# Attention block on eight cores: the row of maxima of units 1 to 3 by two DMAs and a ScalarE copy instead of a TensorE product

## The chip, the cores and the metric

The kernel runs on one Trainium2 chip, with the same program on all 8 cores and one image of the batch on each. The metric is the device time in microseconds of the slowest core. The engines are called by the names of the profile: PE is TensorE (PEld its weight loads), DVE is VectorE, ACT is ScalarE, POOL is GpSimd, SP is SyncE, which here only issues DMAs.

## The reference

For each image, x is 2048 tokens (32 by 64) of 512 features:

```
q = x @ wq + bq            # 2048 x 64
k = x @ wk + bk            # 2048 x 64
v = x @ wv + bv            # 2048 x 512
attn = softmax(q @ k.T)    # over the keys
out = (attn @ v) @ wo + bo + x
```

All is float32.

## The kernel before

The kernel multiplies wv by wo once, so that v already holds the output projection. Each float32 operand of a product is split into a high part (type fp32r) and a low rest, and a product is made as two or three matmuls. The queries are worked on in 4 units of 512 (`u` from 0 to 3, `LAST` = 3), and each unit goes over the 16 tiles of 128 keys (`m` or `t` from 0 to 15). Scores are kept transposed: keys on the partitions, the 512 queries of the unit along the free dimension.

Per key tile the work is this. PE makes the scores in `s_ps` (`scores`, L767 and L768). ACT copies them into a ring in SBUF (`keep_scores`, L433). DVE takes the running maximum over the tiles (`top_scores`, L549). When the row of maxima over all keys is known, DVE adds its negative to the kept scores (`less_max`, L584, out of the PSUM bank `row_ps`), ACT takes the exponential twice, as a high part and in full (`exps`, L441 and L442), DVE makes the low rest (`prob_low`, L591) and sums the probabilities (`add_keys`, L605), and PE weighs v with them into the four banks `o_ps` (`weigh_high` L780 and L781, `weigh_low` L786), 12 matmuls per tile. At the end of a unit DVE sums the key sums over the partitions (`block_sums`, `invert_sums`) and `finish` (L639) scales each of the four `o_ps` banks, adds the residual, and so frees the bank for the next unit (`s_o_free`). The banks are four, one set, so the next unit's first weighing into a bank waits for it.

The units overlap: while PE weighs unit u, tiles 0 to 9 also make the scores of unit u + 1 (`SCORES_P2`). Each engine works through a list that is written out by hand. In step m, DVE does `less_max` of tile m + 3, then `prob_low` and `add_keys` of tile m + 2; ACT does `exps` of tile m + 2. Tiles are numbered through (`n` = 16 u + m), so `less_max(16)`, the first that reads the row of unit 1, is done in step 13 of unit 0.

The row of maxima has to lie on all 128 partitions. `block_max` (step 9, `BLOCKS_AT`) transposes the running maximum in blocks of 32 and reduces it, and `spread_max` (step 10, `QUERY_AT`) reduces the rest to `neg_f`, a tile of 32 partitions by 16 (L564): query 32 f + i stands at partition i, column f. The remaining three operations of `spread_max` split `neg_f` into a high part and a rest (L567, L569) and lay them out against a diagonal (`neg_spread`, L572). `spread_row` on PE (step 12, `ROW_AT`) multiplies that by ones, which leaves the row on all partitions in `row_ps` (L774). `s_turn` counts these steps, 9 per unit (`TURNS`).

SP's list in this part is one output store of 1 MB per unit after `finish` (L337) and a load of 1 MB of x after the store of units 0 and 1 (L340). GpSimd's DMA (L382) adds the bias to that load. The same `spread_max` and `spread_row` also serve unit 0 (`FIRST`), ahead of the loop.

Of the kernel before, what the change touches and what calls it, by code (L numbers as in the profile page):

```python
# [28 lines left out]
def attention_block(nc, x, xT, wkq, bkq_dram, wvT, bv, wo, bo, out):  # L29


    fp32 = mybir.dt.float32
# [4 lines left out]
    P = 128  # L37
# [5 lines left out]
    CH = 512  # L43
    NU = N // CH
    TPU = CH // P
    LAST = NU - 1
# [4 lines left out]
    BK = 32  # L51
    NB = CH // BK
    SLOTS = 3
    TURNS = 9
# [16 lines left out]
    FIRST = 0  # L71
# [16 lines left out]
    BLOCKS_AT = 9  # L88
    QUERY_AT = 10
    ROW_AT = 12  # L90

    with ExitStack() as ctx:
        def sb(name, shape, dt):
            return ctx.enter_context(nc.sbuf_tensor(name, shape, dt))
# [4 lines left out]
        def sem(name):  # L99
            return ctx.enter_context(nc.semaphore(name))  # L100
# [24 lines left out]
        neg_row = sb("neg_row", [P, CH], fp32)  # L125
# [9 lines left out]
        neg_f = sb("neg_f", [BK, NB], fp32)  # L135
# [45 lines left out]
        sum_ps = pb("sum_ps")  # L181
        kq_ps = [max_ps, sum_ps]
        row_ps = [max_ps, sum_ps]

        def xt_src(c):

            if c % SLOTS == 0:
                return xt_in[:, :, :]
            at = NT + (c % SLOTS - 1) * TPX
            return ring[:, at:at + TPX, :].rearrange("p a (b n) -> p (a b) n", n=XC)  # L190
# [47 lines left out]
        s_key_max = sem("s_key_max")  # L238
        s_turn = sem("s_turn")
        s_row_ps = sem("s_row_ps")  # L240

        s_less = sem("s_less")
        s_prob_hi = sem("s_prob_hi")
# [39 lines left out]
            return u * SUMS  # L283

        def turns(u):
            return u * TURNS

        def frees(u):
            return KT + TPU + u * TPU
# [13 lines left out]
        @block.sync  # L303
        def _(sp):
            def load_xT(c):

                if c >= SLOTS:
                    sp.wait_ge(s_xt_lo, 2 * (c - SLOTS) + 2)
                sp.dma_start(xt_src(c), xT_v[c]).then_inc(s_xt_in[c % SLOTS], 16)

            def xnat_unit(c):
                return xnat[:, c % 2 * TPU:(c % 2 + 1) * TPU, :]


            sp.dma_start(w_in[:, 1, :], wo[0:P, :]).then_inc(s_wo_in[0], 16)
            sp.dma_start(w_in[:, 0, 0:HEAD], wvT[0:P, 0:HEAD]).then_inc(s_wv_head, 16)
            sp.dma_start(w_in[:, 0, HEAD:D], wvT[0:P, HEAD:D]).then_inc(s_wv_in[0], 16)
            for k in range(1, KT):
                sp.dma_start(w_in[:, 2 * k, :], wvT[k * P:(k + 1) * P, :]).then_inc(s_wv_in[k], 16)
                sp.dma_start(w_in[:, 2 * k + 1, :], wo[k * P:(k + 1) * P, :]).then_inc(s_wo_in[k], 16)  # L320
            sp.dma_start(wkq_in, wkq.rearrange("(t p) r -> p t r", p=P)).then_inc(s_wkq_in, 16)
            for h in range(2):
                ks = slice(h * KH, (h + 1) * KH)
                sp.dma_start(xt_src(0)[:, ks, :], xT_v[0, :, ks, :]).then_inc(s_xt_head if h == 0 else s_xt_in[0], 16)
            load_xT(1)
            sp.dma_start(bkq[:, :], bkq_dram.rearrange("(r a) -> r a", a=1)).then_inc(s_bkq_in, 16)
            sp.dma_start(bv_col[:, :], bv).then_inc(s_b_in, 16)
            sp.dma_start(bo_row, bo.rearrange("(a n) -> a n", a=1)).then_inc(s_b_in, 16)
            for c in range(2, NX):
                load_xT(c)  # L330
                if 3 <= c < 5:
                    sp.dma_start(xnat_unit(c - 3), x_v[c - 3]).then_inc(s_x_in[c - 3], 16)


            for c in range(LAST):
                sp.wait_ge(s_o_free, frees(c + 1))
                sp.dma_start(out_v[c], xnat_unit(c)).then_inc(s_stored[c], 16)  # L337
                if c + 2 < NU:
                    sp.wait_ge(s_stored[c], 16)
                    sp.dma_start(xnat_unit(c + 2), x_v[c + 2]).then_inc(s_x_in[c + 2], 16)  # L340

            for j in range(TPU - 1):
                sp.wait_ge(s_o_free, frees(LAST) + j + 1)
                sp.dma_start(out_v[LAST, :, j, :], unit_tile(LAST, j)).then_inc(s_stored[LAST], 16)
            for h in range(2):
                cols = slice(h * D // 2, (h + 1) * D // 2)
                sp.wait_ge(s_o_free, frees(LAST) + TPU + h)
                sp.dma_start(out_v[LAST, :, TPU - 1, cols],
                             unit_tile(LAST, TPU - 1)[:, cols]).then_inc(s_stored[LAST], 16)
            for c in range(NU):  # L350
                sp.wait_ge(s_stored[c], 16 if c < LAST else 16 * (TPU + 1))
# [36 lines left out]
        def _(act):  # L388
# [36 lines left out]
            def keep_scores(u, k, t):  # L425

                if u > 0 and t < LATE:
                    act.wait_ge(s_less, tiles(u - 1) + t + 1)
                if u == FIRST and t % 2 == 1 and t < 2 * KT:

                    act.wait_ge(s_bias_part, max(1, t - 1))
                act.wait_ge(s_s_ps, tiles(u) + k + 1)
                nc.scalar.copy(place(u, t), s_ps[k % 2][:, :]).then_inc(s_kept, 1)  # L433
# [38 lines left out]
            for u in range(NU):  # L472
                for m in range(NT):
                    ahead = tiles(u) + m + DEPTH - 1

                    if ahead < NU * NT and m > 0:
                        exps(ahead)
                    if u < LAST:
                        for t in SCORES_P2[m]:
                            keep_scores(u + 1, ORDER_P2.index(t), t)  # L480
                    if m == 0:
                        exps(ahead)

        @block.vector
        def _(dve):
# [75 lines left out]
            def spread_max(u):  # L561

                dve.wait_ge(s_turn, turns(u) + 5)
                nc.vector.tensor_reduce(neg_f[:, :], block_top[0:BK, :, :].rearrange("p a f -> p f a"), AX.X,  # L564
                                        ALU.max, negate=True).then_inc(s_turn, 1)
                dve.wait_ge(s_turn, turns(u) + 6)
                nc.vector.tensor_copy(neg_parts[0:BK, :], neg_f[:, :]).then_inc(s_turn, 1)  # L567
                dve.wait_ge(s_turn, turns(u) + 7)
                nc.vector.tensor_tensor(neg_parts[BK:2 * BK, :], neg_f[:, :], read(neg_parts[0:BK, :]),  # L569
                                        ALU.subtract).then_inc(s_turn, 1)  # L570
                dve.wait_ge(s_turn, turns(u) + 8)
                nc.vector.tensor_tensor(  # L572
                    neg_spread, read(neg_parts[:, :]).rearrange("p (f a) -> p f a", a=1).to_broadcast([P, NB, BK]),
                    own[:, :].rearrange("p (a i) -> p a i", a=1).to_broadcast([P, NB, BK]),
                    ALU.mult).then_inc(s_turn, 1)
# [108 lines left out]
            for u in range(NU):  # L684
                for m in range(NT):
                    n = tiles(u) + m
# [24 lines left out]
        def _(pe):  # L711
# [59 lines left out]
            def spread_row(u):  # L771

                pe.wait_ge(s_turn, turns(u) + TURNS)
                nc.tensor.matmul(row_ps[u % 2][:, :], ones_r[:, :].to_broadcast([P, P]),  # L774
                                 neg_spread.rearrange("p f i -> p (f i)"), start=True, stop=True).then_inc(s_row_ps, 1)
# [79 lines left out]
            for u in range(NU):  # L855

                together = NT - 1 if u < LAST else APART
                if u == LAST:
                    pe.wait_ge(s_kept, NU * NT)
                for m in range(together):  # L860
                    ahead = SCORES_P2[m] if u < LAST else ()

                    for t in ahead[:-1] if m == 0 else ahead:
                        scores(u + 1, ORDER_P2.index(t), t)
                    if u < LAST and m == ROW_AT:
                        spread_row(u + 1)
                    pe.wait_ge(s_prob_hi, tiles(u) + m + 1)
                    for j in range(TPU):
                        if m == 0:
                            pe.wait_ge(s_o_free, frees(u) - TPU + j + 1)  # L870
                        weigh_high(u, m, j, o_parts(u, j))
                        if m == 0 and j == 0 and ahead:
                            scores(u + 1, ORDER_P2.index(ahead[-1]), ahead[-1])
                    pe.wait_ge(s_prob_lo, tiles(u) + m + 1)
                    for j in range(TPU):
                        mm = weigh_low(u, m, j, o_parts(u, j))
                    mm.then_inc(s_weighed, 1)
                for j in range(TPU):
                    for part in o_parts(u, j):
                        for m in range(together, NT):  # L880
                            mm = weigh(u, m, j, [part])
                        mm.then_inc(s_o_ps, 1)
# [39 lines left out]
```

## Time and profile before

| | |
|---|---|
| time, median of 3 runs | 284.26 us (283.91 to 305.57) |
| the profiled execution's time | 284.4 us |
| its span on the slowest core | 282.6 us (cores 280.8 to 282.6) |
| busy: PE, DVE, ACT, POOL | 277.6, 228.9, 140.2, 15.4 us |
| granted TensorE clock, mean of each core | 0.999 to 1.000 |
| DMA, moved by core 0 | 19.37 MB, mean 69 GB/s |

The span goes from the first to the last instruction of the slowest core; the time of the execution holds 1.8 us more. Busy times are sums over the instructions of an engine. Matmuls are pipelined, so one of 0.39 us starts 0.23 us after the one before it, and that step is what it adds to the length of PE's work.

### The profile page before, as it was taken

Reading aid. Unit: us, or ns where it says so; the run is one execution under the profiler, and the core shown is the slowest. Engines: PE = TensorE matmul, PEld = TensorE weight load, DVE = VectorE, ACT = ScalarE, POOL = GpSimd, SP = SyncE. Lnnn points to the kernel's source line nnn. Section 1 sums busy time; section 2 is a strip of 40 time slices with the busy share of each in tenths; the row PEclk is TensorE's granted clock in tenths of the full one; section 3 lists DMA queues with packets and bytes.
Section 4 is the critical chain, followed back from the end, with each engine's and each line's share of the span. In section 5 each row is a group of like instructions: output and inputs, shape, how many; then the busy total and the mean of one; then the engine's idle time right before and its main releaser. Section 6 shows DMA issues by size and latency. Waiting matters only on the chain.

```text
span 282.6 us, 3637 instructions; the slowest of 8 cores (280.8 to 282.6 us)
## 1 busy us (share of the span) xinstructions
PE 277.6 (98%) x1265; PEld 231.0 (82%) x1265; DVE 228.9 (81%) x405; ACT 140.2 (50%) x251; POOL 15.4 (5%) x20
## 2 busy tenths in 40 slices
PE   6999999999999999999999999999999999999995
PEld 6788888888888888888888888888888887888885
DVE  3566568685779999999998899999988999999812
ACT  3576475655367555534755544365555343566100
POOL 1000660300000000000010000001000000000000
PEclk9999999999999999999999999999999999999999
DMA  7849802880000000000456000035700003000022
GB/s 143 293 131 308 278 1 77 150 150 0 2 0 0 0 2 1 0 0 0 158 177 115 2 0 0 0 148 170 131 0 2 0 1 148 3 0 0 0 77 74
DMA packets 7268, 19.37 MB, mean 69 GB/s; under 512 B 849, under 2 KB 1873, under 8 KB 6354
## 3 DMA queue, kind: packets, MB, share of 16 engines
q1 hardware_dynamic: 5138, 14.95, 16.2%
q0 software_dynamic: 2112, 4.19, 8.7%
q8 instruction: 10, 0.16, 0.2%
q14 instruction: 8, 0.07, 0.1%
HBM read 10.75 MB, written 4.19 MB: 53 GB/s over the span
## 4 chain that ended last, share of the span: by engine, by line
PE 97%; DMA 1%; DVE 0%; SPq 0%; issue 0%
PE o_ps L780 20%; PE o_ps L786 20%; PE o_ps L781 20%; PE o_ps L714 6%; PE o_ps L715 6%; PE o_ps L716 6%; PE s_ps L767 5%; PE s_ps L768 5%; DMA ring<-in_wvT_dram 1%; PE o_ps L801 1%; PE s_ps L786 1%; PE s_ps L781 1%; PE s_ps L780 1%; PE max_ps L716 1%; PE max_ps L714 1%; PE max_ps L715 1%
## 5 line engine op out<-in xcount | busy, mean ns | idle before, releaser
L780 PE MATMUL o_ps<-v_hi,prob_hi 128*128 128x512 f32 (+1 forms) x144 | 55.9, 388 | 0.0
L781 PE MATMUL o_ps<-v_lo,prob_hi 128*128 128x512 f32 (+1 forms) x144 | 55.5, 386 | 0.0
L441 ACT ACTIVATE prob_hi<-prob 128x512 fp32r<-128x512 f32 x36 | 22.8, 633 | 47.5 <-PE o_ps L786 35.1
L549 DVE TENSOR_TENSOR key_max<-ring,key_max 128x512 f32<-128x512 f32 x56 | 38.5, 688 | 2.2
L786 PE MATMUL o_ps<-v_hi,prob_lo 128*128 128x512 f32 (+1 forms) x144 | 39.1, 386 | 0.0
L433 ACT COPY ring<-s_ps 128x512 f32<-128x512 f32 x64 | 34.9, 580 | 4.8 <-PE s_ps L768 4.8
L780 PEld LDWEIGHTS o_ps<-v_hi,prob_hi 128*128 128x128 f32 x144 | 27.0, 188 | 6.6 <-DVE xnat L639 1.0
L781 PEld LDWEIGHTS o_ps<-v_lo,prob_hi 128*128 128x128 f32 x144 | 27.0, 188 | 5.4
L786 PEld LDWEIGHTS o_ps<-v_hi,prob_lo 128*128 128x128 f32 x144 | 26.8, 188 | 5.3
L591 DVE TENSOR_TENSOR prob_lo<-prob,prob_hi 128x512 fp32r<-128x512 f32 x36 | 24.7, 685 | 4.0 <-ACT prob L442 4.0
L780 PE MATMUL o_ps<-v_hi,xt_hi 128*128 128x512 f32 x72 | 27.8, 386 | 0.0
L781 PE MATMUL o_ps<-v_lo,xt_hi 128*128 128x512 f32 x72 | 27.7, 386 | 0.0
L442 ACT ACTIVATE prob<-prob 128x512 f32<-128x512 f32 x43 | 26.5, 616 | 0.0
L605 DVE TENSOR_TENSOR key_sum<-key_sum,prob 128x512 f32<-128x512 f32 x37 | 25.4, 686 | 0.0
L441 ACT ACTIVATE xt_hi<-xt_in 128x512 fp32r<-128x512 f32 x18 | 11.4, 633 | 27.3 <-PE o_ps L786 17.6
L767 PE MATMUL s_ps<-q_hh,k_hl 128*128 128x512 f32 x64 | 24.9, 389 | 0.0
L768 PE MATMUL s_ps<-q_ll,k_hl 128*128 128x512 f32 x64 | 24.9, 389 | 0.0
L786 PE MATMUL o_ps<-v_hi,xt_lo 128*128 128x512 f32 x72 | 19.5, 386 | 0.0
L423 ACT CAST v_hi<-o_ps 128x512 fp32r<-128x512 f32 x16 | 9.4, 587 | 19.8 <-PE o_ps L716 19.8
L534 DVE TENSOR_TENSOR v_lo<-o_ps,v_hi 128x512 fp32r<-128x512 f32 x16 | 11.0, 690 | 9.4 <-ACT v_hi L423 9.3
L639 DVE SCALAR_TENSOR_TENSOR xnat<-o_ps,inv_sum,xnat 128x512 f32<-128x512 f32 (+1 forms) x16 | 10.9, 730 | 8.6 <-PE o_ps L786 8.3
L780 PEld LDWEIGHTS o_ps<-v_hi,xt_hi 128*128 128x128 f32 x72 | 13.5, 188 | 2.8
(214 smaller groups left out, 517.7 us busy)
## 6 DMA issues: line engine op xcount, KB each, us to landing
xnat<-in_x_dram SPq DMA_DIRECT2D x4, 1024.0 KB, 7.5
xnat<-bias_row POOLq DMA_DIRECT2D x4, 1024.0 KB, 8.2
out_dram<-xnat SPq DMA_DIRECT2D x3, 1024.0 KB, 4.4
ring<-in_xT_dram SPq DMA_DIRECT2D x5, 512.0 KB, 8.5
ring<-in_wo_dram SPq DMA_DIRECT2D x4, 256.0 KB, 6.6
xt_in<-in_xT_dram SPq DMA_DIRECT2D x2, 512.0 KB, 5.2
ring<-in_wvT_dram SPq DMA_DIRECT2D x3, 256.0 KB, 6.7
out_dram<-xnat SPq DMA_DIRECT2D x3, 256.0 KB, 2.5
```

The costliest lines, as they stand in the source:

```text
L433: nc.scalar.copy(place(u, t), s_ps[k % 2][:, :]).then_inc(s_kept, 1)
L441: nc.scalar.activation(hi_of(n)[:, :], prob[i][:, :], ACT.Exp).then_inc(s_prob_hi, 1)
L442: nc.scalar.activation(prob[i][:, :], prob[i][:, :], ACT.Exp).then_inc(s_prob, 1)
L549: nc.vector.tensor_tensor(key_max[:, :], place(u, t), before, ALU.max).then_inc(s_key_max, 1)
L591: nc.vector.tensor_tensor(lo_of(n)[:, :], prob[n % DEPTH][:, :], read(hi_of(n)[:, :]), ALU.subtract).then_inc(s_prob_lo, 1)
L605: nc.vector.tensor_tensor(key_sum[:, :], before[:, :], prob[n % DEPTH][:, :], ALU.add).then_inc(s_key_sum, 1)
L714: nc.tensor.matmul(ps, stat_hi, mov_hi, start=first, stop=False)
L767: nc.tensor.matmul(s_ps[k % 2][:, :], k_hl[:, s], q_hh[:, unit_cols(u)], start=True, stop=False)
L768: nc.tensor.matmul(s_ps[k % 2][:, :], k_hl[:, s], q_ll[:, unit_cols(u)], start=False, stop=True).then_inc(s_s_ps, 1)
L780: nc.tensor.matmul(ps[:, cols], hi, v_hi[:, m, cols], start=m == 0, stop=False)
L781: nc.tensor.matmul(ps[:, cols], hi, v_lo[:, m, cols], start=False, stop=False)
L786: mm = nc.tensor.matmul(ps[:, cols], lo, v_hi[:, m, cols], start=False, stop=m == NT - 1)
```

## The change

For units 1 to 3, `spread_max` stops after `neg_f`. SP writes `neg_f` to a row of 512 numbers in DRAM, in the order of the queries, and when that has landed it loads the row back onto all 128 partitions of `neg_row` (a buffer that before is only used early, for the bias). ACT waits for that in step 12, after `exps` of tile 14, and copies `neg_row` into `row_ps`, which `less_max` reads as before. PE's `spread_row` is left out there. Unit 0 keeps the way through PE. `s_turn` counts 6 steps for units 1 to 3.

```diff
@@ -88,6 +88,7 @@
     BLOCKS_AT = 9
     QUERY_AT = 10
     ROW_AT = 12
+    QUERY_TURNS = 6
 
     with ExitStack() as ctx:
         def sb(name, shape, dt):
@@ -181,6 +182,7 @@
         sum_ps = pb("sum_ps")
         kq_ps = [max_ps, sum_ps]
         row_ps = [max_ps, sum_ps]
+        row_dram = nc.dram_tensor("row_of_maxima", [CH], fp32, kind="Internal").ap()
 
         def xt_src(c):
 
@@ -238,6 +240,8 @@
         s_key_max = sem("s_key_max")
         s_turn = sem("s_turn")
         s_row_ps = sem("s_row_ps")
+        s_row_out = sem("s_row_out")
+        s_row_in = sem("s_row_in")
 
         s_less = sem("s_less")
         s_prob_hi = sem("s_prob_hi")
@@ -283,7 +287,7 @@
             return u * SUMS
 
         def turns(u):
-            return u * TURNS
+            return TURNS + (u - 1) * QUERY_TURNS if u > 0 else 0
 
         def frees(u):
             return KT + TPU + u * TPU
@@ -333,6 +337,13 @@
 
 
             for c in range(LAST):
+
+                sp.wait_ge(s_turn, turns(c + 1) + QUERY_TURNS)
+                sp.dma_start(row_dram.rearrange("(f i) -> i f", i=BK), neg_f[:, :],
+                             allow_slow_non_contiguous=True).then_inc(s_row_out, 16)
+                sp.wait_ge(s_row_out, 16 * (c + 1))
+                sp.dma_start(neg_row[:, :],
+                             row_dram.rearrange("(a n) -> a n", a=1).to_broadcast([P, CH])).then_inc(s_row_in, 16)
                 sp.wait_ge(s_o_free, frees(c + 1))
                 sp.dma_start(out_v[c], xnat_unit(c)).then_inc(s_stored[c], 16)
                 if c + 2 < NU:
@@ -478,6 +489,9 @@
                     if u < LAST:
                         for t in SCORES_P2[m]:
                             keep_scores(u + 1, ORDER_P2.index(t), t)
+                        if m == ROW_AT:
+                            act.wait_ge(s_row_in, 16 * (u + 1))
+                            nc.scalar.copy(row_ps[(u + 1) % 2][:, :], neg_row[:, :]).then_inc(s_row_ps, 1)
                     if m == 0:
                         exps(ahead)
 
@@ -563,6 +577,8 @@
                 dve.wait_ge(s_turn, turns(u) + 5)
                 nc.vector.tensor_reduce(neg_f[:, :], block_top[0:BK, :, :].rearrange("p a f -> p f a"), AX.X,
                                         ALU.max, negate=True).then_inc(s_turn, 1)
+                if u > FIRST:
+                    return
                 dve.wait_ge(s_turn, turns(u) + 6)
                 nc.vector.tensor_copy(neg_parts[0:BK, :], neg_f[:, :]).then_inc(s_turn, 1)
                 dve.wait_ge(s_turn, turns(u) + 7)
@@ -862,8 +878,6 @@
 
                     for t in ahead[:-1] if m == 0 else ahead:
                         scores(u + 1, ORDER_P2.index(t), t)
-                    if u < LAST and m == ROW_AT:
-                        spread_row(u + 1)
                     pe.wait_ge(s_prob_hi, tiles(u) + m + 1)
                     for j in range(TPU):
                         if m == 0:
```

## Rows read from the trace of the kernel before

**Rows 1.** The page's head, busy times and chain that ended last
```profile
span 282.6 us, 3637 instructions; the slowest of 8 cores (280.8 to 282.6 us)
...
PE 277.6 (98%) x1265; PEld 231.0 (82%) x1265; DVE 228.9 (81%) x405; ACT 140.2 (50%) x251; POOL 15.4 (5%) x20
...
PE 97%; DMA 1%; DVE 0%; SPq 0%; issue 0%
```

**Rows 2.** Timeline of DVE, units 0 to 1: start, us, engine, line
```profile
118.97 0.25 DVE L564 TENSOR_REDUCE neg_f<-block_top 32x16 f32<-32x64 f32 x1
119.25 0.16 DVE L567 CAST neg_parts<-neg_f 32x16 fp32r<-32x16 f32 x1
...
120.26 0.69 DVE L591 TENSOR_TENSOR prob_lo<-prob,prob_hi 128x512 fp32r<-128x512 f32 x1
...
125.06 0.69 DVE L584 TENSOR_TENSOR prob<-sum_ps,ring 128x512 f32<-128x512 f32 x1
125.96 0.69 DVE L591 TENSOR_TENSOR prob_lo<-prob,prob_hi 128x512 fp32r<-128x512 f32 x1 [0.21 <-ACT prob L442]
...
131.69 2.73 DVE L639 SCALAR_TENSOR_TENSOR xnat<-o_ps,inv_sum,xnat 128x512 f32<-128x512 f32 x4
```

**Rows 3.** Timeline of DVE, units 2 to 3
```profile
221.01 0.24 DVE L564 TENSOR_REDUCE neg_f<-block_top 32x16 f32<-32x64 f32 x1
...
227.10 0.68 DVE L584 TENSOR_TENSOR prob<-sum_ps,ring 128x512 f32<-128x512 f32 x1
```

**Rows 4.** Timeline of PE's weight loads at the start of units 1 and 3
```profile
134.71 0.19 PEld L780 LDWEIGHTS o_ps<-v_hi,prob_hi 128*128 128x128 f32 x1
...
235.19 0.19 PEld L780 LDWEIGHTS o_ps<-v_hi,prob_hi 128*128 128x128 f32 x1 [0.30 <-DVE xnat L639]
...
236.51 0.19 PEld L780 LDWEIGHTS o_ps<-v_hi,prob_hi 128*128 128x128 f32 x1 [0.36 <-DVE xnat L639]
```

**Rows 5.** Timeline of PE: spread_row of unit 1, tile 15, the start of unit 3
```profile
121.54 0.40 PE L774 MATMUL sum_ps<-wkq_hi,ones_r 128*128 128x512 f32 x1
121.77 0.39 PE L780 MATMUL o_ps<-v_hi,prob_hi 128*128 128x512 f32 x1
...
129.94 0.39 PE L780 MATMUL o_ps<-v_hi,prob_hi 128*128 128x512 f32 x1
...
234.70 0.39 PE L780 MATMUL o_ps<-v_hi,prob_hi 128*128 128x512 f32 x1
...
237.09 0.97 PE L786 MATMUL o_ps<-v_hi,prob_lo 128*128 128x512 f32 x4
```

**Rows 6.** Timeline of SP: its DMA issues
```profile
134.44 0.35 SPq L337 DMA_DIRECT2D out_dram<-xnat  x1
139.78 0.33 SPq L340 DMA_DIRECT2D xnat<-in_x_dram  x1
```

**Rows 7.** One 5 us stretch: busy time by engine, clock, DMA share, GB/s
```profile
120.00:125.00 5.00, 5.00 (x24) 4.12 (x23) 5.00 (x9) 1.75 (x4) 0.00 (x0) 1.00 0.00 0
```

**Rows 8.** DMA issues by tile: count, KB each, median us to landing
```profile
out_dram<-xnat SPq DMA_DIRECT2D x3, 1024.0 KB, 4.4
out_dram<-xnat SPq DMA_DIRECT2D x3, 256.0 KB, 2.5
out_dram<-xnat SPq DMA_DIRECT2D x2, 128.0 KB, 1.9
bkq<-in_bkq_dram SPq DMA_DIRECT2D x1, 0.5 KB, 10.2
...
xnat<-in_x_dram SPq DMA_DIRECT2D x1, 1024.0 KB, 5.1
```

**Rows 9.** Costliest groups: ACT's copies of a 128x512 tile
```profile
L433 ACT COPY ring<-s_ps 128x512 f32<-128x512 f32 x64 | 34.9, 580 | 4.8 <-PE s_ps L768 4.8
```

**Rows 10.** Timeline of ACT around exps(15)
```profile
124.70 0.63 ACT L441 ACTIVATE prob_hi<-prob 128x512 fp32r<-128x512 f32 x1 [1.31 <-PE o_ps L786]
125.24 0.61 ACT L442 ACTIVATE prob<-prob 128x512 f32<-128x512 f32 x1
```

## The prediction

> **What bounds the kernel now.** I read the page's shares first: PE is busy 98% of the span and the chain that ended last is PE for 97% of it [rows 1]. So a matmul less on PE is worth its issue interval, and work on other engines is worth nothing until PE waits for it. Then I read the stretch in which the row is made and used, engine by engine, at the change from unit 0 to unit 1. The two later changes of unit repeat it: the reduction into neg_f begins 6.1 us before the first less_max that reads the row (118.97 and 125.06 at the first of the three, 221.01 and 227.10 at the last) [rows 2, 3].
>
> On DVE the reader should see a queue without holes. From the reduction at 118.97 to the end of the unit only 0.21 us are idle, ahead of the prob_low at 125.96 [rows 2]. So every delay of the less_max at 125.06 goes on to the four finish operations that begin at 131.69, which free the four o_ps banks. Next I looked at what waits for these: PE's weight loads of the next unit. At unit 1 they don't wait, but the cover is thin. The fourth finish starts near 133.70, since four take 2.73 from 131.69 [rows 2], and ends at 134.42; the fourth bank's weight load starts at 134.71 [rows 4]. That is 0.29 us of slack. At unit 3, which has no scores between its first matmuls, three loads already wait for finish, 0.30 us the first and 0.36 the last [rows 4]. That is 1.0 us, of which part is hidden under matmuls in flight: the four banks' matmul pairs, 8 of 0.23 us from 234.70, would have let the low matmuls begin at 236.5, and they begin at 237.09 [rows 5], about 0.6 us late.
>
> **What the change takes away.** On PE three matmuls of spread_row. One occupies the issue from 121.54 to 121.77, 0.23 us [rows 5]; all three 0.69 us, and this is path. On DVE three operations per unit, from 119.25 to 120.26: 1.01 us each time [rows 2]. DVE doesn't set the end, so by itself this is worth nothing, but it lets the queue reach the less_max of 125.06 about 1.0 us sooner, at 124.05.
>
> **What it adds.** Per unit, on SP: a wait for neg_f, a DMA of 512 separate 4-byte elements to DRAM, a wait for its landing, a DMA of 128 rows of 2 KB back, all from the same 2 KB. On ACT, after exps(14): a wait for that landing and a copy into PSUM. SP's next work is the output store at 134.44 [rows 6], and the transfer share is 0.00 in the stretch [rows 7], so neither queue nor bandwidth is disputed; the output store and the later load stand behind the new wait, but have 9 us and more until their turn. GpSimd's accumulating DMA waits for that load only.
>
> *Where it starts.* neg_f is done at 118.97 + 0.25 = 119.22 [rows 2].
>
> *SP's two handovers.* DVE's last finish ends at 134.42 [rows 2] and SP's store starts at 134.44 [rows 6]. So 0.02 us; for the one after a landing I take twice that, 0.04 us.
>
> *The first transfer.* Nothing here stores 4-byte elements. Bound below: the 128 KB store in rows of 1 KB, 1.9 us; above: the load of bkq, also 4 bytes per element, 10.2 us, but behind a full queue [rows 8]. Each of 16 engines gets 32 elements here against 8 rows there. What that adds, and what partial writes in DRAM cost, no row tells; on empty queues I hold the store to be the nearer kind, and take 2.5 us, as of the 256 KB store [rows 8].
>
> *The second transfer.* 256 KB. Below: the 256 KB store, 2.5 us; above: an undisturbed load of 1 MB, 5.1 us [rows 8]. Between 256 KB and 1 MB stores differ by 4.4 - 2.5 = 1.9 us [rows 8]; 5.1 - 1.9 = 3.2 us, which I take. The same 2 KB being read 128 times may be slower.
>
> *The copy.* An ACT copy of this shape is 0.58 us [rows 9]; with its wake-up and DVE's some 0.65 us.
>
> So with R for the time from neg_f to the landed row, R = 0.02 + 2.5 + 0.04 + 3.2 = 5.76 us (bounds 4.46 and 15.4), and the less_max starts at 119.22 + 5.76 + 0.65 = 125.63, against 125.06 before.
>
> **What that delays.** ACT's wait stands ahead of exps(15) and exps(16); exps(15) ran at 124.70 [rows 10], and now runs after the copy. Its second activation ends 1.15 us later (124.70 to 125.24 + 0.61) [rows 10], so prob_low(15) follows the less_max by 1.2 us, not 0.90. PE itself needs exps(15) only at tile 15, at 129.94 [rows 5]: it is free of this until R is over 8. But DVE's queue slides: finish ends for the fourth bank 134.42 - 125.06 = 9.36 us after the less_max before, 9.66 us after. PE, 0.23 us earlier now, wants the bank at 134.71 - 0.23 = 134.48. PE's loss at unit 1 is therefore 119.22 + R + 0.65 + 9.66 - 134.48 = R - 4.95, if positive; at unit 2 the same. At unit 3 finish sets the start already, so the start moves as finish does, by 119.22 + R + 0.65 + 9.66 - 134.42 = R - 4.89 (the same steps as at unit 1), and against a PE that is 0.23 us earlier that is a loss of R - 4.66, beside the 0.6 us that it has now. DVE's freed 1.01 us buys nothing here: the queue is at the less_max at 124.05 and waits there for the row until 125.63.
>
> Sum: -0.69 + 2(R - 4.95) + (R - 4.66) = 3R - 15.25. At R = 5.76: -0.69 + 1.62 + 1.10 = +2.0 us. The profiled execution took 284.4 us, 1.8 beyond its span of 282.6 [rows 1] and 0.1 above the median of 284.26. 284.4 + 2.0 = 286.4 us, 0.7% slower, which a measurement by 2% calls the same.
>
> A rule speaks against the choice of 2.5 us. The Trainium skill (DMA: Bandwidth & Descriptors, Rules for kernel authors) says that a non-contiguous last dimension becomes one descriptor per element, and its Specifications that transfers under 512 B are done by read-modify-write; no run here shows it for a store, and were it dear it would be the slower rival below. The same page (Anatomy of one DMA, a fit for GpSimd's queue) has 2.0 us fixed plus the bytes at 436 GB/s; an estimate by that is 2.0 + 2.6 us, R = 4.7 and no loss, and the stores of 1.9 and 2.5 us agree with that.
>
> **Rivals.** *Hidden* (R under 4.95): both transfers cost what the stores of 128 and 256 KB cost, R = 4.46. The copy falls into ACT's idle time before 124.70, nothing waits, and unit 3 starts some 0.1 us sooner: -0.69 - 0.1 = -0.8, 283.6 us. For it: the idle queues. Against it: a load takes more than a store, and 32 elements more than 8 rows.
>
> *Slow element store or hot row* (slower): the 4-byte writes, or the reading of one 2 KB row by all engines, cost far more. It becomes over 2% (5.7 us) when 3R - 15.25 = 5.7, R = 6.98. With both transfers at the price of a 1 MB one, 4.4 and 5.1, R = 9.56: +13.4, 297.8 us. For it: the kind is unlike any store in the trace. Against it: 2 KB of data and empty queues.
>
> *No effect*, because DVE's freed 1.01 us covers the row: this is only so at R about 5.08, a point within the forecast.
>
> **Chances.** R between 4.95 and 6.98: 0.48 (284.0 to 290.1, my forecast). Hidden: 0.25. Slower: 0.26, most of it between R of 7 and 9. Anything else: 0.01. The 80% range leaves out a tenth at the top and less at the bottom, since nothing that is saved exceeds some 1 us: 283.2 to R = 7.9, 284.4 + 8.5 = 292.9. Faster by over 2% needs 5.7 us, for which there is nothing: 0.01; within 2%: 0.73; slower: 0.26. Some 2% is what a measurement of this kernel tells from no change.
>
> **What would show it.** In the trace after: no L774 at units 1 to 3; two SP transfers of about 2.5 and 3.2 us right after neg_f; ACT waiting for the second ahead of the copy; DVE idle ahead of the first less_max on the new row; and PE's first weight loads of units 1 to 3 waiting for finish, some 0.8, 0.8 and 1.7 us. If the loads don't wait, hidden is right. It would be wrong if a transfer is over 4 us, if ACT's copy into PSUM costs much more than 0.58 us, or if the loss per unit is not R - 4.95.

## The result: 328.0 us, and the profile after

The changed kernel takes 327.97 us (median) against 284.24 us, a ratio of 1.154 (95% interval 1.152 to 1.156): slower by 43.7 us, far beyond the range of 283.2 to 292.9. Some experiments further down ran while part of the cores were granted a clock of only 0.90; there the spans of those cores that were granted 0.997 or more are compared, before with after, and not the times or a ratio of the slowest core.

The page of the changed kernel, its slowest core (core 4), with the lines that answer to [rows 1], and the granted clock in 40 slices:

```profile
span 326.6 us, 3631 instructions; the slowest of 8 cores (322.8 to 326.6 us)
...
PE 285.7 (87%) x1262; PEld 233.6 (72%) x1262; DVE 226.3 (69%) x396; ACT 141.5 (43%) x254; POOL 15.4 (5%) x20
...
PEclk9999999999999999769999996699999967799999
```

PE was busy for 98% of the span and is now for 87%; the granted clock has three holes, at the ends of the three waits for the row and just behind them. The same core's waits say for what (total us, times, longest):

```profile
SPq L345 <- DMA row_of_maxima<-neg_f: 42.4, 3, 15.0
...
PEld o_ps L796 <- ACT prob_hi L452: 20.3, 2, 10.3
PEld o_ps L796 <- ACT xt_hi L452: 11.8, 1, 11.8
```

SP waits 42.4 us for its own three small stores to land; the prediction had 3 x 2.5 us for them. SP's timeline on core 4: each store of neg_f, and the load that may start only when it has landed:

```profile
118.59 0.34 SPq L342 DMA_DIRECT2D row_of_maxima<-neg_f  x1
133.06 0.33 SPq L345 DMA_DIRECT2D neg_row<-row_of_maxima  x1
...
183.36 0.32 SPq L342 DMA_DIRECT2D row_of_maxima<-neg_f  x1
196.96 0.32 SPq L345 DMA_DIRECT2D neg_row<-row_of_maxima  x1
...
248.39 0.32 SPq L342 DMA_DIRECT2D row_of_maxima<-neg_f  x1
263.75 0.32 SPq L345 DMA_DIRECT2D neg_row<-row_of_maxima  x1
```

The DMA issues by tile (count, KB each, median us to landing), first of core 4, where the 2 KB take longer than any 1 MB of [rows 8]:

```profile
neg_row<-row_of_maxima SPq DMA_DIRECT2D x3, 256.0 KB, 5.4
...
row_of_maxima<-neg_f SPq DMA_DIRECT2D x3, 2.0 KB, 14.5
```

and of core 5:

```profile
neg_row<-row_of_maxima SPq DMA_DIRECT2D x3, 256.0 KB, 12.6
row_of_maxima<-neg_f SPq DMA_DIRECT2D x3, 2.0 KB, 6.3
```

All eight cores are of one of these two kinds. Cores 0, 2, 5 and 7 have stores of 6.3 to 6.8 us (median) and loads of 12.2 to 12.7; cores 1, 3, 4 and 6 have stores of 14.0 to 14.7 and loads of 4.5 to 5.4. Of cores 0 and 1, 2 and 3, 4 and 5, 6 and 7, one is always of each kind, and both have their row 17 to 21 us after neg_f.

What the DMA engines do in that time, on core 4, from 118.5 to 121 us (the first two lines) and from 120 to 133 (the last):

```profile
DMA packets 528, 0.00 MB, mean 1 GB/s; under 512 B 528, under 2 KB 528, under 8 KB 528
...
q1 hardware_dynamic: 528, 0.00, 9.7%
...
DMA packets 0, 0.00 MB, mean 0 GB/s; under 512 B 0, under 2 KB 0, under 8 KB 0
```

The 528 packets (512 elements and 16 more) are all through before 120 us, in 9.7% of 16 engines over 2.5 us, 3.9 us or 7 ns each. Then nothing moves on this core for 13 us, and only then the store counts as landed. The DMA engines pass the small elements on quickly; what takes long comes behind, until the store counts as landed.

The queue behind the row, on DVE of core 4, as in [rows 2]:

```profile
118.32 0.24 DVE L578 TENSOR_REDUCE neg_f<-block_top 32x16 f32<-32x64 f32 x1
...
138.34 0.69 DVE L600 TENSOR_TENSOR prob<-sum_ps,ring 128x512 f32<-128x512 f32 x1 [14.71 <-ACT sum_ps L494]
139.39 0.69 DVE L607 TENSOR_TENSOR prob_lo<-prob,prob_hi 128x512 fp32r<-128x512 f32 x1 [0.36 <-ACT prob L453]
...
145.11 2.73 DVE L655 SCALAR_TENSOR_TENSOR xnat<-o_ps,inv_sum,xnat 128x512 f32<-128x512 f32 x4
```

and on ACT, its copy, which is as long as foreseen ([rows 9]: 0.58):

```profile
137.62 0.59 ACT L494 COPY sum_ps<-neg_row 128x512 f32<-128x512 f32 x1 [15.38 <-DMA neg_row<-row_of_maxima]
```

From the less_max at 138.34 to the finish at 145.11 DVE takes 6.77 us, against 6.63 before. So the stretch behind the row is hardly changed; but the less_max comes 19.8 us after neg_f is done, against 5.8 before. The granted clock in stretches of this core (columns: length, then busy time of PE, PEld, DVE, ACT and POOL, clock, DMA share, GB/s), three at the first row and one at the third, with PE's first matmul of unit 3:

```profile
136.00:138.00 2.00, 0.00 (x0) 0.00 (x0) 0.00 (x0) 0.38 (x1) 0.00 (x0) 0.50 0.53 91
...
142.00:144.00 2.00, 2.00 (x6) 1.59 (x5) 1.87 (x7) 0.44 (x1) 0.00 (x0) 0.50 0.00 0
...
146.00:148.00 2.00, 1.99 (x9) 1.51 (x9) 2.00 (x4) 0.59 (x1) 0.00 (x0) 1.00 0.00 0
...
277.52 0.66 PE L796 MATMUL o_ps<-v_hi,prob_hi 128*128 128x512 f32 x1 [2.11 <-DVE xnat L655]
...
278.00:280.00 2.00, 2.00 (x6) 1.58 (x5) 2.00 (x5) 0.00 (x0) 0.00 (x0) 0.50 0.00 0
```

Having waited for prob_hi for 10 us, PE comes back at the lower of its two levels (0.50, 1.2 GHz). At the first row it is at full speed again by 146, when finish, begun at 145.11, has freed the first bank, so nothing is lost. At the third row PE waits a second time, 2.1 us for finish, and works at 0.50 again behind that, where its work is the path.

### The profile page after: what moved, and what is told of

Read it like the earlier page. It is cut to its first block and busy times, and to the rows that moved or that the text cites. A ratio compares the mean times of both kernels' runs of the same rounds, so it can differ in the third digit from the quotient of the medians.

```text
span 326.6 us, 3631 instructions; the slowest of 8 cores (322.8 to 326.6 us)
## 1 busy us (share of the span) xinstructions
PE 285.7 (87%) x1262; PEld 233.6 (72%) x1262; DVE 226.3 (69%) x396; ACT 141.5 (43%) x254; POOL 15.4 (5%) x20
## 5 line engine op out<-in xcount | busy, mean ns | idle before, releaser
L796 PE MATMUL o_ps<-v_hi,prob_hi 128*128 128x512 f32 (+1 forms) x144 | 58.9, 409 | 22.4 <-ACT prob_hi L452 19.5
L797 PE MATMUL o_ps<-v_lo,prob_hi 128*128 128x512 f32 (+1 forms) x144 | 58.2, 405 | 0.0
L796 PEld LDWEIGHTS o_ps<-v_hi,prob_hi 128*128 128x128 f32 x144 | 28.5, 198 | 30.1 <-ACT prob_hi L452 20.3
L802 PE MATMUL o_ps<-v_hi,prob_lo 128*128 128x512 f32 (+1 forms) x144 | 41.2, 401 | 0.2
L796 PE MATMUL o_ps<-v_hi,xt_hi 128*128 128x512 f32 x72 | 28.8, 401 | 12.3 <-ACT xt_hi L452 11.3
L600 DVE TENSOR_TENSOR prob<-sum_ps,ring 128x512 f32<-128x512 f32 x22 | 15.1, 686 | 31.3 <-ACT sum_ps L494 31.1
L802 PEld LDWEIGHTS o_ps<-v_hi,prob_lo 128*128 128x128 f32 x144 | 28.0, 196 | 7.3 <-DVE prob_lo L607 1.6
L797 PEld LDWEIGHTS o_ps<-v_lo,prob_hi 128*128 128x128 f32 x144 | 28.7, 199 | 5.8
L796 PEld LDWEIGHTS o_ps<-v_hi,xt_hi 128*128 128x128 f32 x72 | 13.9, 193 | 16.0 <-ACT xt_hi L452 11.8
L802 PE MATMUL o_ps<-v_hi,xt_lo 128*128 128x512 f32 x72 | 20.2, 396 | 0.1
L600 DVE TENSOR_TENSOR xt_in<-max_ps,ring 128x512 f32<-128x512 f32 x11 | 7.5, 683 | 15.1 <-ACT max_ps L494 15.0
```

The costliest lines, as they stand in the source:

```text
L600: nc.vector.tensor_tensor(prob[i][:, :], row_ps[u % 2][:, :], place(u, n % NT), ALU.add).then_inc(s_less, 1)
L796: nc.tensor.matmul(ps[:, cols], hi, v_hi[:, m, cols], start=m == 0, stop=False)
L797: nc.tensor.matmul(ps[:, cols], hi, v_lo[:, m, cols], start=False, stop=False)
L802: mm = nc.tensor.matmul(ps[:, cols], lo, v_hi[:, m, cols], start=False, stop=m == NT - 1)
```

## The experiments

The theory after the result: many 4-byte writes packed into a few blocks of DRAM are done one after another, and the neighbour's too. Its rivals: the cost of a 4-byte element in the DMA engines, whatever the target; the cost of each 4-byte write to DRAM, wherever it lies; the reading of one 2 KB row 128 times; something else in the change (the copy, the order on ACT). Each diff below shows only the lines that carry the edit.

**The store in whole rows.** One more transpose of 32x32 on VectorE puts queries that follow each other on one partition:

```diff
-sp.dma_start(row_dram.rearrange("(f i) -> i f", i=BK), neg_f[:, :], ...)
+sp.dma_start(row_dram.rearrange("(f i) -> f i", i=BK), neg_t[0:NB, :])
...
+nc.vector.transpose(neg_t[:, :], neg_wide[:, :])   # neg_f is neg_wide[:, 0:NB]
```

> The store is given whole rows: VectorE transposes neg_f once more (32x32), and SP stores 16 rows of 128 bytes in place of 512 elements of 4. All else as changed. After the change the store lands in 13.6 to 15.3 us on core 4, and the load in 4.5 to 5.7. If the 4-byte writes are the cause: store about 2 us (as the 128 KB stores, 1.9), load about 4.5 us on every core, R = 6.6, and by the sum of the prediction 3 x 6.6 - 15.25 = +4.5, 288.9 us. If reading one 2 KB row 128 times is slow by itself (it took 10 to 13 us on cores 0, 2, 5 and 7): store 2 us, load still 10 to 13 us on half of the cores, R about 14, 284.4 + 27 = 311 us.

DMA issues of core 4:

```profile
neg_row<-row_of_maxima SPq DMA_DIRECT2D x3, 256.0 KB, 3.3
...
row_of_maxima<-neg_t SPq DMA_DIRECT2D x3, 2.0 KB, 1.3
```

The store lands in 1.3 us on all eight cores, the load in a median of 3.0 to 3.3. Reading one row 128 times is therefore not slow, and the loads of 12 us were slow because of the writes. The same bytes, the same place in DRAM: only the shape of the writes differs. Single loads, though, took up to 5.1 us here, at the first of the three rows. The same kernel, timed:

> The store in 16 rows of 128 bytes after one more transpose on VectorE, as looked at before, now timed. There the store landed in 1.3 us and the load in 3.0 to 3.3, so R with the transpose is about 4.7. By the prediction's sum nothing waits at units 1 and 2, and unit 3 starts as before: -0.7 us, ratio 0.9975. If the ScalarE copy or the wait ahead of exps(15) has a price that the sum leaves out: over 1.00.

285.56 us against 283.78, ratio 1.0074 (1.0046 to 1.0102): better than the change by 42 us, but not the 0.9975 expected. Its profile shows loads that are longer than 3.0 to 3.3 us, here on core 4:

```profile
neg_row<-row_of_maxima SPq DMA_DIRECT2D x3, 256.0 KB, 3.8
```

The three loads of that core took 4.5, 3.8 and 3.4. With 1.6 us for transpose, handovers and store, R (from neg_f to the landed row) is 6.1, 5.4 and 5.0; the sum gives -0.69 + 1.15 + 0.45 + 0.34 = +1.3 us. The span of that core was 282.5 us, and the cores of the kernel before have a median of 281.0 in this comparison: +1.5. So the row in rows sits right on the edge of the slack of [rows 4], and the slowest of eight cores falls over it.

**Elements, but apart.**

```diff
-row_dram = nc.dram_tensor("row_of_maxima", [CH], ...)
+row_apart = nc.dram_tensor("row_of_maxima", [CH, P], ...)     # one element per 512 bytes
...
+sp.dma_start(row_apart.rearrange("(f i) e -> i f e", i=BK)[:, :, 0], neg_f[:, :], ...)
```

> The 512 elements of 4 bytes are stored 512 bytes apart, and the row is loaded from the bias input instead (its numbers are not the maxima; the load stays 128 rows of 2 KB from one row of 2 KB). If the cost lies in many engines writing into the same few blocks of DRAM: the store lands in 2 to 3 us, R about 7.1, 284.4 + 6 = 290 us. If each 4-byte write to DRAM costs by itself: the store stays at 7 to 15 us and the time at 310 to 327 us.

DMA issues of core 4:

```profile
neg_row<-in_bo_dram SPq DMA_DIRECT2D x3, 256.0 KB, 3.3
...
row_of_maxima<-neg_f SPq DMA_DIRECT2D x3, 2.0 KB, 1.8
```

1.7 to 2.3 us (medians of the eight cores). The number of 4-byte writes to DRAM is the same as in the change, and the cost is gone. It isn't the write by itself; it is that they lie together.

**Elements, to SBUF.**

```diff
+row_sb = sb("row_sb", [BK, 2 * NB], fp32)
+sp.dma_start(row_sb[:, :].rearrange("i (f e) -> i f e", e=2)[:, :, 0], neg_f[:, :], ...)
```

> The same 512 elements of 4 bytes go to a buffer in SBUF, 8 bytes apart, instead of DRAM; the row is loaded from the bias input (not the maxima). If the cost is one of elements in the DMA engines, whatever the target: the store stays at 7 to 15 us. If it is the writes to DRAM: about 2 us, R = 6.6, about 289 us.

2.0 us on every core. So the DMA engines' cost per element is at most a small part of it.

**How it goes with the number.** First half of the elements, in one KB:

```diff
-row_dram.rearrange("(f i) -> i f", i=BK), neg_f[:, :]
+row_dram.rearrange("(f i) -> i f", i=BK)[:, 0:NB // 2], neg_f[:, 0:NB // 2]
```

> Only columns 0 to 7 of neg_f are stored, 256 elements of 4 bytes in the first KB; the row is loaded from the bias input (not the maxima). If the cost goes by the number of elements or of writes to a block: a store of 14.5 us with 2 us fixed falls to 2 + 6.2 = 8.2 us, and one of 6.6 us to about 4.3. If it is one fixed delay of the landing: it stays at 13 to 15 us.

DMA issues of core 0 and, below, of core 4:

```profile
row_of_maxima<-neg_f SPq DMA_DIRECT2D x3, 1.0 KB, 6.2
```

```profile
row_of_maxima<-neg_f SPq DMA_DIRECT2D x3, 1.0 KB, 12.6
```

Half of the elements take nearly as long as all: 6.1 to 6.5 and 12.6 to 12.8 us (medians) where both cores of a pair stored at the same time. So the time doesn't go by the number. The last of the expected cases, one fixed delay, looks the same; but single elements as such have no such delay, as the ones lying apart show. Then half of them spread over the whole 2 KB:

```diff
-row_dram.rearrange("(f i) -> i f", i=BK), neg_f[:, :]
+row_dram.rearrange("(g h i) -> i g h", h=2, i=BK)[:, :, 0], neg_f[:, :].rearrange("i (g h) -> i g h", h=2)[:, :, 0]
```

> Only the even columns of neg_f are stored: 256 elements of 4 bytes in 8 stretches of 128 bytes, which lie 256 bytes apart over the whole 2 KB; the row is loaded from the bias input (not the maxima). The 256 elements of the first KB took 6.1 to 6.9 us on a core whose neighbour wasn't storing, no less than all 512 did (5.9 to 6.8). If writes to one small block queue behind each other and blocks run side by side, the time goes by the elements in a block (unchanged here): 6 us again. If 1 KB stretches each take their writes one by one (256 in each before, 128 in each here): 2 + 2.2 = about 4 us.

On core 3, two of whose three stores took about 3.5 us:

```profile
row_of_maxima<-neg_f SPq DMA_DIRECT2D x3, 1.0 KB, 3.5
```

The shortest stores of cores 0, 3, 4, 5 and 6 took 3.3 to 3.5 us; the longest, 9.5, was one during which the neighbour stored and loaded. So it goes by how densely a stretch is written and not by how many stretches there are. A quarter, in 512 bytes, asks how long a stretch is:

```diff
+row_dram.rearrange("(f i) -> i f", i=BK)[:, 0:NB // 4], neg_f[:, 0:NB // 4]
```

> Only columns 0 to 3 of neg_f are stored: 128 elements of 4 bytes in the first 512 bytes; the row is loaded from the bias input (not the maxima). All 512 in 2 KB and 256 in 1 KB both took about 6.3 us on a core that nobody disturbed; 256 spread over 2 KB took 3.4. If stretches of 1 KB each take their writes one by one, 128 in one stretch: 3.4 us again. If the blocks are of 256 or 512 bytes, these are as densely written as in the full store: about 6 us.

On core 3, and on core 4:

```profile
row_of_maxima<-neg_f SPq DMA_DIRECT2D x3, 0.5 KB, 6.4
```

```profile
row_of_maxima<-neg_f SPq DMA_DIRECT2D x3, 0.5 KB, 13.3
```

6.4 us again with 128 elements. If the writes to one block queue and the blocks run side by side, the block is over 128 bytes (the even columns leave blocks of 128 as dense as they were, and were faster) and at most 512. Which of 256 and 512 wasn't tried. Nor was a packed store from few DMA engines: whether the writes queue because many engines write into one block at once, or because there are many in it, stays open.

**The neighbour.** The run with half of the elements also shows what the other core adds. SP's timeline on core 0:

```profile
123.26 0.34 SPq L342 DMA_DIRECT2D row_of_maxima<-neg_f  x1
129.49 0.33 SPq L345 DMA_DIRECT2D neg_row<-in_bo_dram  x1
181.80 0.33 SPq L342 DMA_DIRECT2D row_of_maxima<-neg_f  x1
188.16 0.33 SPq L345 DMA_DIRECT2D neg_row<-in_bo_dram  x1
```

and on core 1 (each core's times count from its own start):

```profile
125.10 0.34 SPq L342 DMA_DIRECT2D row_of_maxima<-neg_f  x1
136.68 0.33 SPq L345 DMA_DIRECT2D neg_row<-in_bo_dram  x1
187.89 0.33 SPq L342 DMA_DIRECT2D row_of_maxima<-neg_f  x1
194.77 0.33 SPq L345 DMA_DIRECT2D neg_row<-in_bo_dram  x1
```

At the first row core 1 is 1.8 us later, by its own time, and its store takes 11.6 us. From then on the two don't meet: their stores take 5.8 to 6.9 us, the loads 3.1 to 3.7, and their spans are 307.5 and 316.3 us where the other six cores, which meet at every row, have 325.6 to 333.0. The load here reads the bias input, another place in DRAM, and on cores 2, 5 and 7 it still takes some 11 us: reads can wait for the neighbour's writes, too. They don't always. Core 0's first load took 3.2 us, and by these times it had landed 4 us before core 1's store; that is how core 0 got ahead and the pair parted. Cores 2 and 3 did the same with a quarter of the elements (a store of 12.4 us beside a load of 3.0). What decides it, no run shows. The Trainium skill (HBM Reference, Specifications (TRN2)) says that two NeuronCores share a domain of HBM; the pairs seen here agree with that. Why the two cores' writes add up, when the blocks of one core would run side by side, no run settles.

**The rest of the change.** Without the DMAs, ACT copying what lies in neg_row:

```diff
-act.wait_ge(s_row_in, 16 * (u + 1))
+act.wait_ge(s_turn, turns(u + 1) + QUERY_TURNS)
```

> Both DMAs are left out: ScalarE waits for neg_f alone and copies what lies in neg_row (not the maxima). This is the rest of the change by itself: three matmuls less on TensorE, three operations less per unit on VectorE, one copy more per unit on ScalarE. By the prediction: -0.8 us, ratio 0.997. If the rest of the change carries a part of the 43.7 us (an order that stalls, a dear copy into PSUM): over 1.01.

283.01 us against 283.78, ratio 0.9973 (0.9956 to 0.999). As forecast: 0.8 us is all that the change can give while its row is hidden. And with the slow store issued, but waited for only in the next unit:

```diff
+if u > 1: dve.wait_ge(s_row_out, 16 * (u - 1))     # ahead of the reduction into neg_f
```

> The store of 512 elements is issued as in the change, but nobody waits for it within its unit; the load is left out, and ScalarE copies what lies in neg_row (not the maxima) as soon as neg_f is there. If the whole loss is the wait for the row, the store under way disturbs nothing: as without both DMAs, 0.997. If the element writes hinder other work (the output stores, the loads of x, another core): over 1.005.

The stores take 6.3 to 12.7 us (median by core), but the cores at full clock span a median of 280.3 us (28 spans) against 281.1 of the kernel before (52 spans): -0.8 again. The store under way slows none of the computing. What it does to other transfers this run can't say, as none is under way at the time; but with no load on any core, the slow stores still take 12.5 to 12.7 us (cores 3, 5 and 7), so it is the neighbour's store, and not its load, that holds them up.

**A pure delay.**

```diff
+for k in range(5):
+    sp.dma_start(row_dram.rearrange("(f i) -> f i", i=BK), neg_t[0:NB, :]).then_inc(s_row_out, 16)
+    sp.wait_ge(s_row_out, 16 * (5 * c + k + 1))
```

> As the store in rows, but done five times one after the other, each waited for, ahead of the load: a pure delay of 4 x 1.35 us. R = 4.7 + 5.4 = 10.1 us. By the prediction's sum 3R - 15.25 = +15 us, ratio 1.053. If TensorE's waits of some 5 us cost more than their length (a lower granted clock after them): some us more, ratio 1.06. If the slopes are less than one per unit (other work takes up the wait): under 1.04.

304.36 us, ratio 1.0735 (1.0697 to 1.0772): more than both figures. Again the loads are longer than assumed; on the profiled slowest core, core 2:

```profile
neg_row<-row_of_maxima SPq DMA_DIRECT2D x3, 256.0 KB, 4.3
row_of_maxima<-neg_t SPq DMA_DIRECT2D x15, 2.0 KB, 1.3
```

Its loads took 3.9, 4.3 and 4.8, so the three R add up to 3 x 7.0 + 13.0 = 34, and the sum gives 34 - 15.25 = +18.7 us of the +20.6 measured. The rest goes with the clock, as far as the trace tells. From the first neg_f to the second it is 6.45 us more than the 51.0 before, and R - 4.95 - 0.23 is 6.5, as it should be: the clock was 0.51 from 133 to 136 us, but finish begins only at 137.00. From the second to the third it is 6.8 us more, and R, 10.8 there, gives only 5.6. There PE kept its clock through the wait for the row, waited once more for finish and began the next unit at the lower level, where a matmul starts 0.43 us after the one before it:

```profile
194.46 0.77 PE L803 MATMUL o_ps<-v_hi,xt_hi 128*128 128x512 f32 x1 [2.86 <-DVE xnat L662]
...
195.45 0.63 PE L790 MATMUL s_ps<-q_hh,k_hl 128*128 128x512 f32 x1
195.88 0.63 PE L791 MATMUL s_ps<-q_ll,k_hl 128*128 128x512 f32 x1
...
194.00:196.00 2.00, 1.54 (x4) 1.28 (x5) 2.00 (x4) 0.00 (x0) 0.00 (x0) 0.50 0.00 0
```

So a wait costs more than its length where the slow stretch falls behind finish: 1.2 us here. At the third row it does so again, with a clock of 0.50 from 252 to 258 us.

**A version with more slack.** Rows as above; neg_f made right behind the block maxima, one less_max earlier; less_max reads the loaded row from SBUF:

```diff
-nc.scalar.copy(row_ps[(u + 1) % 2][:, :], neg_row[:, :]).then_inc(s_row_ps, 1)
-nc.vector.tensor_tensor(prob[i][:, :], row_ps[u % 2][:, :], place(u, n % NT), ALU.add)
+row = row_ps[0] if u == FIRST else row_of(u)       # neg_row, or the free wkq_hi for unit 2
+nc.vector.tensor_tensor(prob[i][:, :], row[:, :], place(u, n % NT), ALU.add)
```

> The store in rows, neg_f made right after the block maxima (one less_max earlier, 0.6 us), and less_max of units 1 to 3 reads the loaded row from SBUF itself, without ScalarE's copy (0.6 us less) and without ACT's wait ahead of exps(15). The row may then take R = 4.95 + 1.2 = 6.1 us before TensorE waits; with a store of 1.3 and loads of 3.0 to 4.5 us R is 4.7 to 6.1: nothing waits, -0.7 to -1 us, ratio 0.997. If the earlier reduction holds up the less_max behind it, or the slowest of the eight cores still meets a later load: 1.000 to 1.004.

> The version with the store in rows, neg_f one less_max earlier and the row read from SBUF without ScalarE's copy, timed once more, since the comparison before it was taken at a clock of 0.90 on some cores. On the cores at full clock its spans had been 0.8 us below those of the kernel before. If the row is hidden on all eight cores: ratio 0.997. If the slowest core still meets a late load: 1.000 to 1.004.

On cores at full clock the spans have medians of 280.5 us (16 spans; before 281.1, 52 spans) and 280.2 (34; before 280.9, 50): 0.6 and 0.7 us less than before. The one execution of it with all cores at full clock took 282.78 us, the one of the kernel before in the same comparison 284.11. PE's loads wait for finish as before, 1.0 us in all, on a core whose loads of the row took 4.6 us (median), and 1.2 us on one with 5.0. So the way through DRAM can be hidden, and is then worth about what the copy alone was worth, about 0.25%; that this holds for the slowest of all eight cores rests on that one execution.

## Why the prediction was wrong

- **What bounds the kernel, and what is saved: right.** PE set the end, and the change without the wait gives 0.8 us (0.9973), the figure of the hidden rival.
- **The first transfer, 2.5 us: the step that failed.** It measured 13.6 to 15.3 us on core 4, and 6.3 to 6.8 (medians) on the cores that don't wait for their neighbour's store; the store in rows, 1.3. The prediction saw that no row showed partial writes in DRAM, and then held the 256 KB store in whole rows to be the nearer kind. Its upper bound was of another kind, too: the 10.2 us of bkq are a load of elements into SBUF, behind a full queue, and elements stored into SBUF take 2.0.
- **The second transfer, 3.2 us: right where nothing disturbs it** (3.0 to 3.3), wrong here: 4.0 to 5.7 on the cores with the slow store, 9.9 to 13.5 on their neighbours. A row of one core shows nothing of a collision between cores that reach the same step together.
- **The sum, 3R - 15.25: right to about 1 us of 44.** On core 4, R is 137.56 - 118.56 = 19.0, then 19.3 and 20.7 us, in all 59.0, and 59.0 - 15.25 = 43.8. Its first neg_f comes 0.7 us earlier than that of [rows 2] (118.56, not 119.22), so the span should be 282.6 - 0.7 + 43.8 = 325.7 us; it is 326.6. On the other seven cores it comes within 1.3 us. From the first neg_f to the second it fits: 183.09 - 118.32 = 64.8 us, 13.75 more than the 51.0 before; R - 4.95 - 0.23 is 13.8. So it does from the second to the third, 14.0 and 14.1. The wait itself stands elsewhere than the signs said: with R over 8 PE waits mostly for the exponentials (20.3 and 11.8 us), and only then for finish.
- **What the wait does to the clock** was not in the sum. At the first two rows it cost nothing: the periods fit, and PE was back at full speed when finish freed the first bank. At the third the clock was low behind finish, where six matmuls start 0.43 us apart and not 0.23; the missing 0.9 us must lie there.
- **The rivals.** The slower one named the mechanism (4-byte writes that cost far more) and its point, R = 6.98; it had a chance of 0.26, and its price, 297.8, was far too low. The range ended at R = 7.9, although the prediction's own upper bound was 15.4, which is 315 us by its sum, and the trace held nothing that bounded such a store from above.
- **The rule against the change.** The Trainium skill (DMA: Bandwidth & Descriptors, Rules for kernel authors) was right that each element becomes a descriptor (528 packets). The Trainium skill's read-modify-write of transfers below 512 bytes (the same page, Specifications) isn't by itself what is dear here: rows of 128 bytes land in 1.3 us and single elements 512 bytes apart in 1.7 to 2.3. The Trainium skill's fit for GpSimd's queue (the same page, Anatomy of one DMA) had given an estimate of R = 4.7 and no loss; this store, on SP's queue, took 14.5 us by itself. For the stores of 128 and 256 KB an estimate by that fit is 2.3 and 2.6 us, and they took 1.9 and 2.5 [rows 8].

## What to carry to other kernels

Transpose a small result on chip, so that its store to DRAM goes out in rows; elements of 4 bytes that are packed together in DRAM cost 6 us and more, and neighbouring cores can pay for each other. A transfer that has no counterpart in the trace has no upper bound there either: if a sum has a slope of three per us of it, measure the transfer first, on all cores at once. And a little work taken off a bound engine is worth just that (0.8 us), while a long wait put in its place costs all of its length beyond the slack, here some 5 us, once per unit, and some more where the engine comes back at the lower clock.

## What was not expected of the hardware

- A store whose packets are through in under half a microsecond (7 ns each) can land 13 us later, with no DMA engine of that core busy in between.
- Its time doesn't go by the number of elements: 512, 256 and 128 packed 4-byte elements all take some 6 to 7 us alone; 256 at half the density take 3.4, and 512 at one per 512 bytes 1.7 to 2.3.
- Two neighbouring cores that store so together take 6.3 and 14.5 us, and the first one's load 10 to 13 in place of 3.2, some 11 even where it reads other data; but not every time.
